# Graph attention on eight cores: six relus of a layer moved from ScalarE to VectorE

## The chip, the cores and the metric

The kernel runs on all 8 cores of one Trainium2 chip. Each core computes one of 8 graphs, and no core speaks to another. The metric is the device time of the slowest core in microseconds. Three runs of the kernel before gave 340.44 us in the median (340.06 to 340.74).

## The reference

A graph has 1024 nodes with 128 features and a 0/1 adjacency matrix. Four blocks follow one another, each as `x = x + block(relu(layernorm(x)), adj)`: three steps of a gated graph network, attention with 8 heads, and two single-head graph attention layers. Only the last two are touched here. Such a layer is, per graph:

```python
Wh  = h @ W
src = Wh @ a[:128, 0]            # one number for a query node
dst = Wh @ a[128:, 0]            # one number for a key node
e = leaky_relu(src[:, None] + dst[None, :], negative_slope=0.2)
scores = where(adj > 0, e, -9e15)
attention = softmax(scores, axis=2)
out = attention @ Wh             # then elu in the first layer, relu in the second
```

## The kernel before

Nodes lie in T = 8 tiles of P = 128. The two graph attention layers are the loop over k (0 and 1; "first" and "second layer" in the text). Each computes the scores transposed, with the keys on the partitions and 512 queries in a row, so a layer has STEPS = 16 steps u: half of the queries `u // 8`, tile of keys `u % 8`. The leaky relu is written as relu((1-0.2)(src + dst)) + 0.2 dst + 0.2 src, where what depends on the query alone is folded into a row that is subtracted. Step u has these parts:

- relu(u), ScalarE, L782: `gy[u % 8] = relu(f1row + column 1 of fcol)`, 128x512 in float32, all in SBUF. It runs RELUS_AHEAD = 4 steps ahead of its use.
- In the ten BANK_STEPS (0 to 4, 6, 8, 10, 12, 14) TensorE adds mask and row in a PSUM bank (gat_scores, L1128 and L1077), and exponent(u) on VectorE (L580) adds bank, column 2 of fcol and relu.
- In the six ROW_STEPS (5, 7, 9, 11, 13, 15) masked_row(u) on VectorE (L590) adds mask, column and row in SBUF (`gw_sum`, two buffers, in the memory of k_rows), one step ahead of its use, and exponent(u) (L576) adds the relu to that.
- exp(u), ScalarE, L814, writes one of four buffers `gp`.
- products(u), TensorE, L1174: 4 blocks of queries times the key tile of Wh, in float32, eight matmul instructions a step, summed over 8 steps in PSUM.

Every engine works its own instructions off in the order written out in the code, and counts semaphores up for the others. VectorE's order in a layer: row_maxima(0 to 4) (L549, TensorE fills its banks), maxima(0); then for each u: masked_row(u+1) if that is a row step (for step 9 it comes only behind exponent(8)), exponent(u), and behind exponent 0, 2 and 3 another row_maxima, behind exponent(4) maxima(1), which makes the row that the second half subtracts. Behind exponent 12, 13 and 14 stands the epilogue of the first half (L601 to L629). Behind the loop follow, in the first layer, the normalisation of the result (L359 to L374), and then the epilogue of the second half.

ScalarE's order: exp(u), at u = 5 a copy top_rows(1) (L787) on which gat_scores(8) waits, relu(u+4), and at u = 0 and 6 a copy save_less_top (L794), which masked_row needs for its half.

TensorE's order: before products(u) it issues the gat_scores of up to u+2, from u = 6 on up to u+4, then waits for exp(u).

Of the kernel before, what the change touches and what calls it, by code (L numbers as in the profile page):

```python
# [8 lines left out]
ALU = mybir.AluOpType  # L9
# [22 lines left out]
YBUFS, GBUFS = 8, 4  # L32
STEPS = 2 * T
RELUS_AHEAD = 4
# [4 lines left out]
ROW_STEPS = (5, 7, 9, 11, 13, 15)  # L39
BANK_STEPS = tuple(u for u in range(STEPS) if u not in ROW_STEPS)  # L40
# [29 lines left out]
def build(nc, x, adj, adj_t, nodemask, gru_pack, late_pack, gat_w, out):  # L70
    with ExitStack() as ctx:
        def sb(name, shape, dt=F32):
            return ctx.enter_context(nc.sbuf_tensor(name, shape, dt))

        def sem(name):
            return ctx.enter_context(nc.semaphore(name))
# [52 lines left out]
        fcol = sb("fcol", [P, T, 3])  # L129
# [4 lines left out]
        halves = (slice(0, HALF), slice(HALF, N))  # L134
# [14 lines left out]
        f1row = qp[:, 0:2, :].rearrange("p a n -> p (a n)").bitcast(F32)  # L149
        gy, gp = work[:, 0:YBUFS, :], work[:, YBUFS:YBUFS + GBUFS, :]  # L150
# [12 lines left out]
        def score_bank(u):  # L163


            n = BANK_STEPS.index(u)
            return (4, 7)[n % 2] if u < T else (4, 7, 5, 6)[n % 4]
# [5 lines left out]
        def sums(k, half):  # L173
# [16 lines left out]
                 "proj_ready part1_ready rest_ready part2_ready part3_ready rows0_in keys0_in rows_in maxpart_ready maxrow_ready rowmax_done "  # L190
                 "slot_ready slot_free v_psum v_ready score_ready prob_ready pv_done pair_saved "
                 "wh_psum wh_ready f2_ready f1_psum f1_ready fcol_saved alone_ready alone_psum alone_saved "
                 "small less_one top_ready top_psum toprow_ready lesstop_psum lesstop_ready wsum_ready gscore_ready relu_ready arg_ready gprob_ready "
                 "gpv_step gout_ready elu_out result_ready mask_in divided ctx_in rcp_ready spread_ready last_divided wo_ready gfold_ready").split()
        S = {n: sem(n) for n in names}
        stage_in = [sem(f"stage_in{k}") for k in range(STAGES)]
# [125 lines left out]
        def _(dve):  # L322
            v = nc.vector
# [220 lines left out]
            for k in range(2):  # L544
# [24 lines left out]
                def exponent(u):  # L569


                    y = gy[:, u % YBUFS, :]
                    if u in ROW_STEPS:
                        dve.wait_ge(S["wsum_ready"], k * len(ROW_STEPS) + ROW_STEPS.index(u) + 1)
                        dve.wait_ge(S["relu_ready"], k * STEPS + u + 1)
                        v.tensor_tensor(y, gw_sum[:, ROW_STEPS.index(u) % 2, :], y, ALU.add).then_inc(S["arg_ready"], 1)  # L576
                        return
                    dve.wait_ge(S["gscore_ready"], k * len(BANK_STEPS) + BANK_STEPS.index(u) + 1)
                    dve.wait_ge(S["relu_ready"], k * STEPS + u + 1)
                    v.scalar_tensor_tensor(out=y, in0=psum[:, score_bank(u), :], scalar=fcol[:, u % T, 2:3], in1=y,  # L580
                                           op0=ALU.add, op1=ALU.add).then_inc(S["arg_ready"], 1)

                def masked_row(u):


                    half, t = u // T, u % T
                    dve.wait_ge(S["lesstop_ready"], 2 * k + half + 1)
                    if u in ROW_STEPS[2:]:
                        dve.wait_ge(S["arg_ready"], k * STEPS + u - 3)
                    v.scalar_tensor_tensor(out=gw_sum[:, ROW_STEPS.index(u) % 2, :], in0=noedge_t[:, t, halves[half]],  # L590
                                           scalar=fcol[:, t, 2:3], in1=less_top[:, half, :],
                                           op0=ALU.add, op1=ALU.add).then_inc(S["wsum_ready"], 1)
# [49 lines left out]
                for u in range(STEPS):  # L642
                    if u + 1 in ROW_STEPS and u != T:
                        masked_row(u + 1)
                    exponent(u)
                    if u == T:
                        masked_row(u + 1)
                    if u in (0, 2, 3):

                        t = TH + 1 + (0, 2, 3).index(u)  # L650
                        dve.wait_ge(S["rowmax_done"], k * T + t - 1)
                        row_maxima(t)
                    elif u == 4:
                        maxima(1)
                    elif u == T + 4:
                        for _ in range(3 if k == 0 else 2):
                            next(first_half, None)
                    elif u in (T + 5, T + 6):
                        next(first_half, None)
# [12 lines left out]
        def _(act):  # L672
            a = nc.scalar

            def turn_in(k, banks=(0, 1), hs=(0, 1)):

                for h in hs:
                    act.wait_ge(S["turned"], 2 * k + h + 1)
                    a.activation(hT[:, h * HALF:(h + 1) * HALF], psum[:, banks[h], :], ACT.Relu).then_inc(S["hT_ready"], 1)
# [74 lines left out]
            for k in range(2):  # L754
                turn_in(2 + k, bank_a[k], (0, 1) if k == 0 else (1,))

                def projected(b):


                    tiles = slice(b * PER_BANK, min((b + 1) * PER_BANK, T))  # L760
                    n = tiles.stop - tiles.start
                    return tiles, psum[:, wh_banks[k][b], 0:n * WEXT].rearrange("p (t c) -> p t c", c=WEXT)

                def columns(b):
                    act.wait_ge(S["wh_psum"], WH_BANKS * k + b + 1)
                    tiles, o = projected(b)
                    a.copy(fcol[:, tiles, :], o[:, :, D:WEXT]).then_inc(S["fcol_saved"], 1)

                def states(b):
                    tiles, o = projected(b)  # L770
                    a.copy(wh[:, tiles, 0:D], o[:, :, 0:D]).then_inc(S["wh_ready"], 1)


                for h in range(2):
                    act.wait_ge(S["f1_psum"], 2 * k + h + 1)
                    a.copy(f1row[:, halves[h]], psum[:, f1_bank[h], :]).then_inc(S["f1_ready"], 1)
                def relu(u):


                    if u >= YBUFS:  # L780
                        act.wait_ge(S["gprob_ready"], k * STEPS + u - YBUFS + 1)
                    a.activation(gy[:, u % YBUFS, :], f1row[:, halves[u // T]], ACT.Relu, bias=fcol[:, u % T, 1:2]  # L782
                                 ).then_inc(S["relu_ready"], 1)

                def top_rows(half):
                    act.wait_ge(S["top_psum"], 2 * k + half + 1)
                    a.copy(top_row[:, halves[half]], psum[0:PARTS, bank_a[k][1], :].bitcast(BF16)[:, 0:HALF]  # L787
                           ).then_inc(S["toprow_ready"], 1)


                def save_less_top(half):

                    act.wait_ge(S["lesstop_psum"], 2 * k + half + 1)
                    a.copy(less_top[:, half, :], psum[:, wh_banks[k][2], :]).then_inc(S["lesstop_ready"], 1)  # L794

                columns(0)
                act.wait_ge(S["f1_ready"], 2 * (k + 1))
                act.wait_ge(S["fcol_saved"], WH_BANKS * k + 1)
                for u in range(2):
                    relu(u)  # L800
                for b in range(1, WH_BANKS):
                    columns(b)
                for b in range(WH_BANKS):
                    states(b)
                act.wait_ge(S["fcol_saved"], WH_BANKS * (k + 1))
                for u in range(2, RELUS_AHEAD - 1):
                    relu(u)
                top_rows(0)
                relu(RELUS_AHEAD - 1)
                for u in range(STEPS):  # L810
                    act.wait_ge(S["arg_ready"], k * STEPS + u + 1)
                    if u >= GBUFS:
                        act.wait_ge(S["gpv_step"], k * STEPS + u - GBUFS + 1)
                    a.activation(gp[:, u % GBUFS, :], gy[:, u % YBUFS, :], ACT.Exp).then_inc(S["gprob_ready"], 1)  # L814
                    if u == TOP_AT:
                        top_rows(1)
                    if u + RELUS_AHEAD < STEPS:
                        relu(u + RELUS_AHEAD)
                    if u in (0, T - 2):
                        save_less_top(u // TH)  # L820
                    if k == 0 and u == T + 5:
                        act.wait_ge(S["gout_ready"], 1)
                        a.activation(gexp[:, 0, :], gup[:, 0, :], ACT.Exp).then_inc(S["elu_out"], 1)
                if k == 0:
                    turn_in(3, bank_a[1], (0,))
                    act.wait_ge(S["gout_ready"], 2)
                    a.activation(gexp[:, 1, :], gup[:, 1, :], ACT.Exp).then_inc(S["elu_out"], 1)
# [407 lines left out]
```

## Time and profile before

| | us |
|---|---|
| median of 3 runs | 340.44 |
| profiled execution, its own time | 339.42 |
| its span on the slowest core (core 0) | 337.4 |
| spans of the 8 cores | 333.5 to 337.4 |
| TensorE busy in it | 295.8 (88%) |
| VectorE busy | 223.9 (66%) |
| ScalarE busy | 156.8 (46%) |

The shares of the span say little on this change, since they mix four blocks. The two graph attention layers take the span from about 256 us to its end. Read them in the timeline of each engine: a row gives the start, the time from the start of its first to the end of its last instruction, the instructions that it merges, and in brackets the idle time in front of it with what ended it. Durations overlap a little: the next instruction of an engine starts before the one ahead has ended, so the cost of one in a full queue is the distance of two starts.

### The profile page before, as it was taken

How to read it: one execution, taken by the hardware profiler on the slowest of the kernel's cores; microseconds unless marked ns; L12 is line 12 of the kernel's file. 1: busy time of each engine (PE TensorE's matmuls, PEld its weight loads, DVE VectorE, ACT ScalarE, POOL GpSimd, SP SyncE). 2: the span in 40 equal slices, each digit the busy share in tenths (PEclk: the TensorE clock that was granted, in tenths of full speed). 3: DMA queues.
4: the chain of work that ended last, by engine and by line, in shares of the span. 5: the costliest groups of instructions: out<-in, count | busy, mean ns of one | idle time of the engine just before them, and what ended most of it. 6: DMA issues, size and time to landing. Idle time of an engine off the chain costs nothing.

```text
span 337.4 us, 4079 instructions; the slowest of 8 cores (333.5 to 337.4 us)
## 1 busy us (share of the span) xinstructions
PE 295.8 (88%) x1425; PEld 134.1 (40%) x1441; DVE 223.9 (66%) x461; ACT 156.8 (46%) x290; POOL 52.7 (16%) x32
## 2 busy tenths in 40 slices
PE   8698999966846499999999899999899989799894
PEld 3343444433511033323332333222475458444674
DVE  2865556478549948826884986432077799848994
ACT  1306343341610035576555655667314778227791
POOL 4106964098200000000000000000023000110000
PEclk9999999999769579999999999999979999899999
DMA  6998030400179700000000000000000000000001
GB/s 188 314 267 242 1 124 0 123 5 0 31 138 121 85 3 0 0 3 0 0 2 2 17 2 0 1 18 16 3 0 0 1 2 0 2 0 0 1 2 62
DMA packets 6099, 14.99 MB, mean 44 GB/s; under 512 B 1456, under 2 KB 1712, under 8 KB 6080
## 3 DMA queue, kind: packets, MB, share of 16 engines
q1 hardware_dynamic: 5984, 14.55, 18.3%
q0 software_dynamic: 96, 0.20, 0.2%
q8 instruction: 11, 0.18, 0.2%
q14 instruction: 8, 0.07, 0.1%
HBM read 10.63 MB, written 0.52 MB: 33 GB/s over the span
## 4 chain that ended last, share of the span: by engine, by line
PE 59%; DVE 18%; issue 9%; ACT 9%; DMA 2%; POOL 1%; SPq 0%; DVEq 0%; ACTq 0%; POOLq 0%
PE banks L1011 9%; PE banks L1000 8%; PE banks L998 7%; PE banks L942 7%; PE banks L882 6%; PE banks L837 3%; PE banks L1080 3%; DVE work L580 2%; PE banks L871 2%; PE banks L892 2%; DVE xn L374 2%; PE banks L894 2%; PE banks L893 2%; PE banks L1019 1%; DMA xs<-in_x 1%
## 5 line engine op out<-in xcount | busy, mean ns | idle before, releaser
L471 DVE CUSTOM_DVE_ANT_0 h_parts<-banks,noedge 128x1024 bf16<-128x1024 f32 x64 | 76.9, 1223 | 19.7 <-PE banks L942 17.3
L740 ACT ACTIVATE work<-banks 128x512 f32<-128x512 f32 x128 | 67.9, 601 | 46.7 <-PE banks L1000 46.5
L942 PE MATMUL banks<-k_rows,q_rows 96*128 96x512 bf16 x128 | 42.0, 422 | 10.1 <-DMA k_rows<-kp 5.6
L1000 PE MATMUL banks<-q_rows,k_rows 99*128 99x512 bf16 x128 | 48.6, 380 | 1.1 <-issue 0.6
L998 PE MATMUL banks<-noedge_t,identb_s 128*128 128x512 bf16 x116 | 44.1, 381 | 1.1 <-ACT work L740 1.1
L290 POOL TENSOR_TENSOR rstd<-var,minus_half 128x4 f32<-128x4 f32 x8 | 8.1, 1018 | 201.0 <-DVE var L368 201.0
L1174 PE MATMUL banks<-wh,work 128*128 128x129 f32 x256 | 33.6, 283 | 3.0 <-ACT work L814 2.9
L304 POOL TENSOR_SCALAR noedge_t<-stage 128x1024 bf16<-128x1024 int32 x8 | 30.1, 3766 | 34.4 <-DMA stage<-in_adj_t 34.0
L1011 PE MATMUL banks<-work,vp 128*32 128x512 f32 x256 | 33.8, 605 | 0.0
L1174 PEld LDWEIGHTS banks<-wh,work 128*128 128x128 f32 x256 | 30.0, 191 | 7.3 <-ACT work L814 5.5
L942 PEld LDWEIGHTS banks<-k_rows,q_rows 96*128 96x128 bf16 x128 | 11.1, 103 | 38.5 <-issue 17.7
L814 ACT ACTIVATE work<-work 128x512 f32<-128x512 f32 x32 | 19.9, 622 | 9.4 <-DVE work L580 6.7
L998 PEld LDWEIGHTS banks<-noedge_t,identb_s 128*128 128x128 bf16 x128 | 12.4, 97 | 27.6 <-ACT work L740 13.4
L882 PE MATMUL banks<-edge,h_parts 128*128 128x512 f16 x96 | 22.2, 379 | 1.0 <-ACT h_parts L693 0.6
L549 DVE CUSTOM_DVE_ANT_0 h_parts<-banks,noedge 128x1024 bf16<-128x1024 f32 x16 | 19.0, 1218 | 5.6 <-PE banks L1080 5.6
L782 ACT ACTIVATE work<-qp,fcol 128x512 f32<-128x512 f32 x32 | 22.6, 711 | 0.2
L837 PE MATMUL banks<-edge 128*128 128x512 f16 x84 | 20.7, 394 | 0.4 <-issue 0.3
L486 DVE RECIPROCAL stage<-banks 128x512 f32<-128x512 f32 x3 | 10.1, 3358 | 13.5 <-PE banks L950 13.5
L1000 PEld LDWEIGHTS banks<-q_rows,k_rows 99*128 99x128 bf16 x128 | 12.6, 98 | 11.6 <-issue 0.3
L580 DVE SCALAR_TENSOR_TENSOR work<-banks,fcol,work 128x512 f32<-128x512 f32 x20 | 14.8, 746 | 3.2 <-PE banks L1077 3.2
L882 PEld LDWEIGHTS banks<-edge,h_parts 128*128 128x128 f16 x96 | 9.1, 98 | 15.8 <-issue 3.4
L740 ACT ACT_TABLE_LOAD x1 | 1.3, 1283 | 29.7 <-PE banks L1000 29.7
(151 smaller groups left out, 358.0 us busy)
## 6 DMA issues: line engine op xcount, KB each, us to landing
stage<-in_adj SPq DMA_DIRECT2D x8, 512.0 KB, 12.2
stage<-in_adj_t SPq DMA_DIRECT2D x8, 512.0 KB, 5.7
q_rows<-qp SPq DMA_DIRECT2D x6, 192.0 KB, 6.5
k_rows<-kp SPq DMA_DIRECT2D x6, 192.0 KB, 12.3
late_s<-in_late_pack SPq DMA_DIRECT2D x1, 898.0 KB, 16.4
gru_s<-in_gru_pack SPq DMA_DIRECT2D x1, 643.0 KB, 7.5
xs<-in_x SPq DMA_DIRECT2D x1, 512.0 KB, 4.7
out<-stage SPq DMA_DIRECT2D x2, 256.0 KB, 2.1
```

The lines of the kernel that those rows point to most:

```text
L304: pool.tensor_scalar(noedge_t[:, t, :], stage[:, k, :], 0.0, NO_EDGE, ALU.is_le, ALU.mult).then_inc(noedge_t_ready, 1)
L471: v.tensor_tensor_reduce(junk[:, n % 2, :], two_banks(bank), noedge[:, t, :], 1.0, LOWEST, ALU.add, ALU.max, rowmax[:, hp, a * T + t:a * T ...
L580: v.scalar_tensor_tensor(out=y, in0=psum[:, score_bank(u), :], scalar=fcol[:, u % T, 2:3], in1=y, op0=ALU.add, op1=ALU.add).then_inc(S["ar ...
L740: a.activation(work[:, n % PROBS, :], psum[:, 4 + n % 3, :], ACT.Exp).then_inc(S["prob_ready"], 1)
L782: a.activation(gy[:, u % YBUFS, :], f1row[:, halves[u // T]], ACT.Relu, bias=fcol[:, u % T, 1:2]).then_inc(S["relu_ready"], 1)
L837: mm(psum[:, bank, :], source[:, 0:P], source[:, 0:HALF], start=True, stop=True)
L882: last = mm(psum[:, 2 + h, :], m[:, s * P:(s + 1) * P], edge01[:, s, halves[h]], start=(m is h_hi and s == 0), stop=(m is h_lo and s == T ...
L942: last = mm(psum[:, bank + h, :], q_rows[0:ROWS, 2 * hp + a, t * P:(t + 1) * P], k_rows[0:ROWS, 2 * hp + a, halves[h]], start=True, stop=True)
L998: mm(psum[:, 4 + n % 3, :], identb_s[:], noedge_t[:, kt, (j % 2) * HALF:(j % 2 + 1) * HALF], start=True, stop=False)
L1000: mm(psum[:, 4 + n % 3, :], k_rows[0:ROWS + PARTS, 2 * hp + j // 2, kt * P:(kt + 1) * P], q_rows[0:ROWS + PARTS, 2 * hp + j // 2, (j % 2) ...
L1011: last = mm(psum[SLOT * j:SLOT * (j + 1), 7, :], vp[:, kt, 2 * hp + j // 2, :], work[:, (4 * n + j) % PROBS, :], start=(kt == 0), stop=(kt ...
L1174: last = mm(o[:, i // 2, i % 2, 0:D + 1], gp[:, u % GBUFS, i * P:(i + 1) * P], wh[:, t, 0:D + 1], start=(t == 0 and i % 2 == 0), stop=(t = ...
```

## The change

In the six row steps the relu leaves ScalarE. VectorE computes it in masked_row(u), just ahead of the sum for that step, as one tensor_scalar with the column added and the maximum with zero taken. A new semaphore rowrelu_ready counts these, and relu_ready now counts only the ten bank steps. For steps 9 to 15 VectorE waits, as ScalarE did, for the exp that read the buffer of `gy` last (step u - 8). ScalarE issues relu(u+4) only where that is a bank step.

```diff
@@ exponent(u), VectorE
                     if u in ROW_STEPS:
                         dve.wait_ge(S["wsum_ready"], k * len(ROW_STEPS) + ROW_STEPS.index(u) + 1)
-                        dve.wait_ge(S["relu_ready"], k * STEPS + u + 1)
+                        dve.wait_ge(S["rowrelu_ready"], k * len(ROW_STEPS) + ROW_STEPS.index(u) + 1)
                         v.tensor_tensor(y, gw_sum[:, ROW_STEPS.index(u) % 2, :], y, ALU.add).then_inc(S["arg_ready"], 1)
                         return
                     dve.wait_ge(S["gscore_ready"], k * len(BANK_STEPS) + BANK_STEPS.index(u) + 1)
-                    dve.wait_ge(S["relu_ready"], k * STEPS + u + 1)
+                    dve.wait_ge(S["relu_ready"], k * len(BANK_STEPS) + BANK_STEPS.index(u) + 1)
@@ masked_row(u), VectorE
                     half, t = u // T, u % T
+                    if u >= YBUFS:
+                        dve.wait_ge(S["gprob_ready"], k * STEPS + u - YBUFS + 1)
+                    v.tensor_scalar(gy[:, u % YBUFS, :], f1row[:, halves[half]], fcol[:, t, 1:2], 0.0, ALU.add, ALU.max
+                                    ).then_inc(S["rowrelu_ready"], 1)
                     dve.wait_ge(S["lesstop_ready"], 2 * k + half + 1)
@@ the loop over u, ScalarE
-                    if u + RELUS_AHEAD < STEPS:
+                    if u + RELUS_AHEAD in BANK_STEPS:
                         relu(u + RELUS_AHEAD)
```

## Rows read from the trace of the kernel before

**Rows 1.** Timeline of VectorE, second layer, from masked_row(5) to exponent(14).
```profile
315.25 0.75 DVE L590 SCALAR_TENSOR_TENSOR k_rows<-noedge_t,fcol,k_rows 128x512 f32<-128x512 bf16 x1
...
317.21 0.16 DVE L563 SCALAR_TENSOR_TENSOR gx<-gx,gm 128x4 f32<-128x4 f32 x1 [0.40 <-DVE gx L560]
...
318.10 0.69 DVE L576 TENSOR_TENSOR work<-k_rows,work 128x512 f32<-128x512 f32 x1
318.71 0.74 DVE L590 SCALAR_TENSOR_TENSOR k_rows<-noedge_t,fcol,k_rows 128x512 f32<-128x512 bf16 x1
319.37 0.74 DVE L580 SCALAR_TENSOR_TENSOR work<-banks,fcol,work 128x512 f32<-128x512 f32 x1
320.03 0.68 DVE L576 TENSOR_TENSOR work<-k_rows,work 128x512 f32<-128x512 f32 x1
321.24 0.75 DVE L580 SCALAR_TENSOR_TENSOR work<-banks,fcol,work 128x512 f32<-128x512 f32 x1 [0.53 <-PE banks L1077]
322.18 0.75 DVE L590 SCALAR_TENSOR_TENSOR k_rows<-noedge_t,fcol,k_rows 128x512 f32<-128x512 bf16 x1 [0.19 <-ACT k_rows L794]
...
327.02 0.75 DVE L610 TENSOR_TENSOR work<-banks,rinv 128x256 f32<-128x256 f32 x2
...
329.56 0.74 DVE L580 SCALAR_TENSOR_TENSOR work<-banks,fcol,work 128x512 f32<-128x512 f32 x1
```

**Rows 2.** Timeline of ScalarE, second layer: exp 4, 5, a relu, exp 6, exp 14.
```profile
316.70 0.63 ACT L814 ACTIVATE work<-work 128x512 f32<-128x512 f32 x1 [1.22 <-DVE work L580]
...
318.82 0.63 ACT L814 ACTIVATE work<-work 128x512 f32<-128x512 f32 x1 [0.88 <-DVE work L576]
...
319.83 0.72 ACT L782 ACTIVATE work<-qp,fcol 128x512 f32<-128x512 f32 x1
320.45 0.61 ACT L814 ACTIVATE work<-work 128x512 f32<-128x512 f32 x1
...
330.34 1.23 ACT L814 ACTIVATE work<-work 128x512 f32<-128x512 f32 x2 [1.29 <-DVE work L580]
```

**Rows 3.** Timeline of TensorE, second layer: products 4, 5, 10 to 13, 14 and 15.
```profile
317.38 1.16 PE L1174 MATMUL banks<-wh,work 128*128 128x129 f32 x8 [0.72 <-ACT work L814]
...
319.51 1.16 PE L1174 MATMUL banks<-wh,work 128*128 128x129 f32 x8 [0.65 <-ACT work L814]
...
327.02 3.84 PE L1174 MATMUL banks<-wh,work 128*128 128x129 f32 x32
331.02 2.05 PE L1174 MATMUL banks<-wh,work 128*128 128x129 f32 x16 [0.16 <-ACT work L814]
```

**Rows 4.** Timeline of VectorE, start of the kernel: two tensor_scalar with constants.
```profile
10.93 0.76 DVE L391 TENSOR_SCALAR work<-xn 128x512 f32<-128x512 f32 x2
```

**Rows 5.** The two of Rows 4 by line (min/median/max ns).
```profile
L391 DVE TENSOR_SCALAR work<-xn x2: 423/424/424, 10.9 to 11.3; 128x512 f32<-128x512 f32 x2
```

**Rows 6.** Timeline of VectorE, first layer: exponent(8), masked_row(9), normalisation.
```profile
277.49 0.75 DVE L580 SCALAR_TENSOR_TENSOR work<-banks,fcol,work 128x512 f32<-128x512 f32 x1 [0.53 <-PE banks L1077]
278.43 0.75 DVE L590 SCALAR_TENSOR_TENSOR k_rows<-noedge_t,fcol,k_rows 128x512 f32<-128x512 bf16 x1 [0.19 <-ACT k_rows L794]
...
290.51 1.11 DVE L374 TENSOR_SCALAR xn<-xs,mv,rstd 128x128 f32<-128x128 f32 x4 [1.16 <-POOL rstd L290]
```

**Rows 7.** Timeline of core 3: first row maximum, products(5), and the last reciprocal.
```profile
253.78 1.22 DVE L549 CUSTOM_DVE_ANT_0 h_parts<-banks,noedge 128x1024 bf16<-128x1024 f32 x1 [2.23 <-PE banks L1080]
...
315.34 2.09 PE L1174 MATMUL banks<-wh,work 128*128 128x129 f32 x8 [0.65 <-ACT work L814]
...
333.19 0.18 DVE L601 RECIPROCAL rinv<-banks 128x4 f32<-128x4 f32 x1 [3.81 <-PE banks L1174]
```

**Rows 8.** The same two of core 5, which kept its clock.
```profile
254.23 1.23 DVE L549 CUSTOM_DVE_ANT_0 h_parts<-banks,noedge 128x1024 bf16<-128x1024 f32 x1 [2.23 <-PE banks L1080]
...
329.36 0.18 DVE L601 RECIPROCAL rinv<-banks 128x4 f32<-128x4 f32 x1 [2.21 <-PE banks L1174]
```

**Rows 9.** Window of core 3 (us, PE, PEld, DVE, ACT, POOL busy, PEclk, DMA share, GB/s).
```profile
316.00:317.00 1.00, 1.00 (x6) 1.00 (x6) 0.55 (x1) 1.00 (x3) 0.00 (x0) 0.50 0.06 16
```

More of the change, by code:

```diff
@@ L192, in build @@
                  "wh_psum wh_ready f2_ready f1_psum f1_ready fcol_saved alone_ready alone_psum alone_saved "
-                 "small less_one top_ready top_psum toprow_ready lesstop_psum lesstop_ready wsum_ready gscore_ready relu_ready arg_ready gprob_ready "
+                 "small less_one top_ready top_psum toprow_ready lesstop_psum lesstop_ready wsum_ready rowrelu_ready gscore_ready relu_ready arg_ready gprob_ready "
                  "gpv_step gout_ready elu_out result_ready mask_in divided ctx_in rcp_ready spread_ready last_divided wo_ready gfold_ready").split()
```

## The prediction

> **What bounds the kernel now.** The page's shares point to TensorE, but an edit is worth what its own stage makes of it, so I read the timelines of the three engines side by side, from 256 us to the end, first the second layer, then the first. What the reader is to see there: in steps 3 to 7 and again in steps 9 to 15 VectorE works without a gap. Its only idle times from exponent(1) to exponent(15) are 0.53 us ahead of exponent(8), 0.19 us ahead of masked_row(9), and 0.40 us inside maxima(1), which the first layer doesn't have [rows 1]. The exps that TensorE waits for are themselves released by VectorE: exp 4, 5 and 14 follow idle times of ScalarE of 1.22, 0.88 and 1.29 us, each ended by exponent of the same step [rows 2], and TensorE then waits 0.72, 0.65 and 0.16 us ahead of products 4, 5 and 14 [rows 3]. In between, from products(5) to products(13), TensorE has no gap; there it is the bound and both others have a little room. So the layer is held in turn by VectorE (up to exponent(5)), TensorE (the middle), and again VectorE (the last pair). ScalarE bounds nothing here by itself, although it is full from exp(5) to exp(11).
>
> **What is removed.** 12 relus, six in each layer. One costs ScalarE 0.62 us in its full queue (319.83 to 320.45) [rows 2]: 12 x 0.62 = 7.4 us of ScalarE. I cost their removal at nothing on the path: exp 5 and 14 started within 0.05 us of the end of their exponent (318.10 + 0.69, 329.56 + 0.74) [rows 1, 2], so no relu stood in their way, and exp 6 to 13 lie under TensorE's full queue. Waits for relu_ready held nobody, since the relus ran four steps ahead.
>
> **What is added.** 12 tensor_scalar on VectorE, 128x512 float32, SBUF to SBUF, one column operand and one constant. The trace has no such instruction, so its cost r (distance of starts in a full queue) comes from neighbours. With two constants: 0.76 us for two with 0.424 us for one, so 0.76 - 0.42 = 0.34, more closely 0.33 us [rows 4, 5]. The column: masked_row and exponent of a bank step, with a column, take 0.66 us from start to start, exponent of a row step, without one, 0.60 (318.10 to 318.71 to 319.37) [rows 1], so 0.06 more. I take r = 0.33 + 0.06 = 0.39 us. Bounds: 0.33 if the column is free, 0.66 if a column makes it as slow as its neighbour with two tensors. I exclude a negative cost, as the instruction is new work on its engine. Against 0.66 speaks the normalisation's tensor_scalar: four of 128 elements with two columns start (1.11 - 0.34) / 3 = 0.26 us apart, 0.34 us being the length of one [rows 6]; without the columns, 2 x 0.06, that is 0.14. From 0.14 for 128 to 0.33 for 512 elements are 0.5 ns an element. Tensor with tensor gives 0.60 for 512 and 0.75 - 0.42 = 0.33 for 256, 0.42 being the length of one [rows 1], 1.05 ns an element. So the form with columns keeps the fast rate, and r is nearest to 0.39.
>
> The waits added on VectorE (exp of step u - 8) were met long before; the wait ahead of exponent(u) for the relu is met, since masked_row lies between. Behind a waiting VectorE all later exponents queue, and exp and products behind those. No DMA and no work of SP or GpSimd moves; GpSimd has nothing in these stretches.
>
> **The sum, second layer.** "Shift" is the delay against the kernel before.
> 1. relu(5) stands ahead of masked_row(5) in a queue without gaps [rows 1]: exponent(4) shifts by r = 0.39. With it shift exp 4, maxima(1), exponent(5), exp(5) and products(5), since each of them waits for the one ahead [rows 2, 3].
> 2. relu(7) shifts exponent 6 and 7 by 2r = 0.78. exponent(7) would leave VectorE free at 320.63 + 0.78 = 321.41. exponent(8) waits for gat_scores(8), which stands behind products(5) in TensorE's queue: 321.24 + 0.39 = 321.63. Shift 0.39; the second relu is hidden in the 0.61 us between 320.63 and 321.24.
> 3. relu(9) stands behind exponent(8): masked_row(9) can start at 321.63 + 0.66 + 0.39 = 322.68. It also waits for ScalarE's copy. exponent(6) ends at 319.37 + 0.74 + 0.78 = 320.89, so exp(6) starts at 320.92 instead of 320.45, and the copy behind it shifts by 0.47: 322.18 + 0.47 = 322.65. The later one holds: 322.68, a shift of 0.50. The 0.19 us of idle time is used up here.
> 4. relu 11, 13 and 15 meet a queue without gaps: exponent 14 and 15 shift by 0.50 + 3 x 0.39 = 1.67 us.
> 5. TensorE's queue has shifted by 0.39 (step 1): products(13) ends at 327.02 + 3.84 + 0.39 = 331.25. exp(14) starts at 330.34 + 1.67 = 332.01 and products(14) at 331.02 + 1.67 = 332.69. So the loop ends 1.67 us later, and the epilogue behind it too.
>
> **First layer.** The same waits stand at the same places, 0.53 and 0.19 us [rows 6], and the steps give the same: 0.39, 0.39, 0.50, then 3 x 0.39. Behind exponent(15) VectorE goes straight on to the statistics and, after GpSimd, to the normalised rows at 290.51 [rows 6], for which TensorE waits. All of it shifts by 1.67 us.
>
> Sum: 2 x 1.67 = 3.34 us. The profiled execution took 339.42 us, which becomes 342.76. It lies 1.02 us below the median of the runs shown, and the same shift on the median gives 343.78; I forecast 343.8. By the bounds of r: with 0.33 step 3 gives 0.38 and the layer 0.38 + 0.99 = 1.37, in all 343.2. With 0.66 step 2 gives 2 x 0.66 - 0.61 = 0.71, step 3 321.24 + 0.71 + 0.66 + 0.66 - 322.18 = 1.09, the layer 1.09 + 1.98 = 3.07, in all 346.6.
>
> **Rivals.**
> Faster: ScalarE sets the pace. For it speaks that ScalarE has no gap from exp(5) to exp(11) and that a relu moved saves 0.62 us there and costs only 0.39 elsewhere. If TensorE's waits ahead of products 4, 5 and 14, in sum 1.53 us [rows 3], came from relus in ScalarE's queue, they would go in both layers: 340.4 - 3.1 = 337.4. It decides from the point at which an exp starts later than its argument is there while TensorE is idle. Against it: the idle times of ScalarE ahead of these very exps [rows 2].
> The Trainium skill speaks for this rival: its page "ScalarE: Activation LUTs", section "Rules for kernel authors", assigns relu, max and add to VectorE and not to ScalarE. The trace agrees on the price of the operation itself (0.39 worked out against 0.62), but the rule looks at one operation and not at which engine the stage waits for.
>
> No change: the relus vanish in VectorE's gaps. These are 0.53 + 0.19 us, with 0.4 in maxima(1), for 2.34 us of new work in each layer, so two or three of six would have to cost nothing at all and the rest still less than r. Time 340 to 341.
>
> Whole length: if each new instruction held VectorE for its full length, 0.42 + 0.06 = 0.48, step 3 gives 321.24 + 0.48 + 0.66 + 0.48 - 322.18 = 0.68, the layer 0.68 + 1.44 = 2.12, the time 344.7. Against it: instructions of 0.74 to 0.75 us start 0.66 apart [rows 1].
> The page "VectorE: DVE Perf Modes" of the Trainium skill, section "The DRAIN you can't avoid", has the next operation start only when the pipeline is empty, which is this rival; the starts in this trace come about 0.08 us earlier than that.
>
> Clock: TensorE's granted clock falls. On core 3 it fell from 1.00 to 0.50 (2.4 to 1.2 GHz) just behind the two waits ahead of products 4 and 5 of the second layer; products(5) took 2.09 us in place of 1.16 [rows 3, 7, 9]. From the first row maximum to the last reciprocal core 3 took 79.41 us and core 5, with the clock kept and the same waits, 75.13: 4.28 us [rows 7, 8]. Core 3 was early and so did not set the time. The change lengthens the first of these waits from 0.72 to 1.11 us, in both layers. If a late core falls in one layer, TensorE is the bound there and hides the later relus: that layer costs 4.28 + 0.39 in place of 1.67, the time is 343.8 + 3.0 = 346.8.
>
> **How the numbers follow.** Forecast 58%. Clock on a late core 20%. Whole length 8%, slow rate (r = 0.66) 4%. No change 6%, faster 4%. The range runs from 342.4 to 347.0: below from 343.2, less 0.4 for the spread of the runs and 0.4 for the idle time in maxima(1), which could go with the new timing; above from the clock's case. It leaves out the 10% of the last two rivals. A measurement of this kernel can tell about 0.2% (0.7 us) from no change: slower 0.90, same 0.06, faster 0.04.
>
> **What would show it.** The new line has 12 tensor_scalar of about 0.48 us, 0.39 apart from the next start; ScalarE's relu 20 instead of 32. VectorE's wait ahead of exponent(8) falls from 0.53 to about 0.2 and the one ahead of masked_row(9) to nothing. TensorE's wait ahead of products(4) grows to 1.1 us, and ahead of products(14) to 1.4 us (332.69 - 331.25), in the second layer. Each layer is 1.67 us longer between its first row maximum and its last exponent. The forecast is wrong if the wait ahead of products(14) doesn't grow, if r isn't near 0.39, or if the clock falls in rows where it didn't.

## The result and the profile after

The changed kernel takes 343.02 us in the median of 20 runs, against 340.71 us for the kernel before in 20 runs beside it: a ratio of 1.0065 (1.0045 to 1.0085), 2.2 us slower. A second comparison, in the experiments below, gave 1.0095 (1.0074 to 1.0116), 3.2 us. The forecast was 343.8, in a range from 342.4 to 347.0; from the median of 340.44 us that it started from, that is 3.34 us slower. A few executions, one of the 20 of the changed kernel, ran with the cores of a die at a lower granted clock throughout; ratios and means leave them out.

The profiled execution took 342.12 us, 2.70 us more than the one before, with a span of 340.2 us on its slowest core, now core 4 (337.4 us before, on core 0). Its two layers lie as follows. Timeline of VectorE on core 4, the first row maximum of the first layer, the first normalised rows, and the reciprocals that end both layers:

```profile
256.78 1.22 DVE L549 CUSTOM_DVE_ANT_0 h_parts<-banks,noedge 128x1024 bf16<-128x1024 f32 x1 [2.23 <-PE banks L1084]
...
292.15 1.11 DVE L374 TENSOR_SCALAR xn<-xs,mv,rstd 128x128 f32<-128x128 f32 x4 [1.16 <-POOL rstd L290]
293.18 0.18 DVE L605 RECIPROCAL rinv<-banks 128x4 f32<-128x4 f32 x1
...
336.05 0.18 DVE L605 RECIPROCAL rinv<-banks 128x4 f32<-128x4 f32 x1 [2.21 <-PE banks L1178]
```

The first layer, from the first row to the second reciprocal, takes 293.18 - 256.78 = 36.40 us. On every core of the kernel before it took 34.68 to 34.70 us. On core 5 it ran from 254.23 us [rows 8] to this row:

```profile
288.91 0.17 DVE L601 RECIPROCAL rinv<-banks 128x4 f32<-128x4 f32 x1
```

This length is a much finer measure than the time of the kernel, since it doesn't contain the stages ahead, and repeats to a few hundredths of a microsecond as long as the clock stays up in it. I use it for all kernels below: T1 for the first layer, T2 from there to the reciprocal that ends the second. A stretch in which TensorE's granted clock stands at 0.50 in place of 1.00 is called a dip below. Some cores have a short one just behind the first layer, others one of 7 to 10 us in the middle of a layer, behind the waits ahead of products 4 and 5. Before: T1 34.69, T2 40.45 to 40.49, together 75.15 us (75.13 to 75.18) on the four cores whose granted clock stayed at 1.00. After: 36.39 and 41.83, together 78.22 us (core 0).

The new instructions in the second layer, timeline of VectorE on core 4, which answers to [rows 1]:

```profile
316.85 0.48 DVE L589 TENSOR_SCALAR work<-qp,fcol 128x512 f32<-128x512 f32 x1
317.25 0.75 DVE L594 SCALAR_TENSOR_TENSOR k_rows<-noedge_t,fcol,k_rows 128x512 f32<-128x512 bf16 x1
317.91 0.75 DVE L580 SCALAR_TENSOR_TENSOR work<-banks,fcol,work 128x512 f32<-128x512 f32 x1
318.57 0.16 DVE L559 TENSOR_SCALAR gm<-mf 128x4 f32<-128x4 f32 x1
318.64 0.15 DVE L560 SCALAR_TENSOR_TENSOR gx<-mf,fcol 128x4 f32<-128x4 f32 x1
318.84 0.16 DVE L563 SCALAR_TENSOR_TENSOR gx<-gx,gm 128x4 f32<-128x4 f32 x1
...
322.06 0.68 DVE L576 TENSOR_TENSOR work<-k_rows,work 128x512 f32<-128x512 f32 x1
322.87 0.75 DVE L580 SCALAR_TENSOR_TENSOR work<-banks,fcol,work 128x512 f32<-128x512 f32 x1
323.54 0.48 DVE L589 TENSOR_SCALAR work<-qp,fcol 128x512 f32<-128x512 f32 x1
323.93 0.75 DVE L594 SCALAR_TENSOR_TENSOR k_rows<-noedge_t,fcol,k_rows 128x512 f32<-128x512 bf16 x1
```

The relu stands 0.40 us ahead of what follows it and is 0.48 us long. The gap ahead of exponent(8), 0.61 us before counted from when exponent(7) leaves VectorE free (0.60 us behind its start), is 322.87 - 322.06 - 0.60 = 0.21 us. The gap ahead of masked_row(9) is gone. So is the idle time of 0.40 us inside maxima(1) (L560 to L563), which the forecast had left standing. The two relu groups over both layers, by line and shape (ScalarE, VectorE):

```profile
L786 ACT ACTIVATE work<-qp,fcol 128x512 f32<-128x512 f32 x20 | 14.1, 714 | 0.2
...
L589 DVE TENSOR_SCALAR work<-qp,fcol 128x512 f32<-128x512 f32 x12 | 5.8, 480 | 0.0
```

TensorE in the second layer, products 4, 5, 10 to 13, and 14 and 15, answering to [rows 3]:

```profile
319.37 1.16 PE L1178 MATMUL banks<-wh,work 128*128 128x129 f32 x8 [1.11 <-ACT work L818]
...
321.14 1.16 PE L1178 MATMUL banks<-wh,work 128*128 128x129 f32 x8 [0.30 <-ACT work L818]
...
328.65 4.14 PE L1178 MATMUL banks<-wh,work 128*128 128x129 f32 x32
333.96 2.05 PE L1178 MATMUL banks<-wh,work 128*128 128x129 f32 x16 [1.16 <-ACT work L818]
```

The wait ahead of products(4) is 1.11 us as forecast, the one ahead of products(5) fell from 0.65 to 0.30 (the idle time of maxima(1) again), and the one ahead of products(14) grew from 0.16 to 1.16 us. Products 10 to 13 take 4.14 us where they took 3.84 [rows 3]: a wait of 0.2 to 0.3 us now stands inside this row, ahead of products(13). The first layer shows it by itself (TensorE, core 4, products 13, then 14 and 15):

```profile
286.78 1.16 PE L1178 MATMUL banks<-wh,work 128*128 128x129 f32 x8 [0.24 <-ACT work L818]
...
289.11 2.36 PE L1178 MATMUL banks<-wh,work 128*128 128x129 f32 x16 [1.17 <-ACT work L818]
```

In front of exp 14 ScalarE now idles 1.69 us where it was 1.29 [rows 2]; it is released by VectorE:

```profile
333.28 1.23 ACT L818 ACTIVATE work<-work 128x512 f32<-128x512 f32 x2 [1.69 <-DVE work L580]
```

### The profile page after: what moved, and what is told of

It is laid out like the page before. It is cut to its first block, busy times and chain, and to the rows that moved or that the text cites. A ratio compares the mean times of both kernels' runs of the same rounds, so it can differ in the third digit from the quotient of the medians.

```text
span 340.2 us, 4079 instructions; the slowest of 8 cores (337.3 to 340.2 us)
## 1 busy us (share of the span) xinstructions
PE 299.1 (88%) x1425; PEld 134.3 (39%) x1441; DVE 225.7 (66%) x473; ACT 150.2 (44%) x278; POOL 52.0 (15%) x32
## 4 chain that ended last, share of the span: by engine, by line
PE 61%; DVE 18%; issue 10%; ACT 6%; DMA 2%; POOL 1%; SPq 0%; DVEq 0%; ACTq 0%
PE banks L1015 9%; PE banks L1004 8%; PE banks L1002 7%; PE banks L946 7%; PE banks L886 6%; PE banks L841 5%; PE banks L875 3%; DVE work L580 3%; PE banks L1084 2%; PE banks L896 2%; DVE xn L374 2%; PE banks L898 2%; PE banks L897 2%; DVE h_parts L549 1%; DMA xs<-in_x 1%
## 5 line engine op out<-in xcount | busy, mean ns | idle before, releaser
L946 PE MATMUL banks<-k_rows,q_rows 96*128 96x512 bf16 x128 | 43.2, 436 | 8.8 <-DMA k_rows<-kp 5.6
L304 POOL TENSOR_SCALAR noedge_t<-stage 128x1024 bf16<-128x1024 int32 x8 | 29.4, 3680 | 35.9 <-DMA stage<-in_adj_t 35.5
L841 PE MATMUL banks<-edge 128*128 128x512 f16 x84 | 22.7, 423 | 0.4 <-issue 0.3
L875 PE MATMUL banks<-hT,gru_s 128*128 128x512 f32 x24 | 12.9, 674 | 1.9 <-ACT q_rows L691 1.9
```

Source lines behind the costliest of these rows:

```text
L304: pool.tensor_scalar(noedge_t[:, t, :], stage[:, k, :], 0.0, NO_EDGE, ALU.is_le, ALU.mult).then_inc(noedge_t_ready, 1)
L841: mm(psum[:, bank, :], source[:, 0:P], source[:, 0:HALF], start=True, stop=True)
L875: mm(psum[:, 4 + 2 * gate + h, :], whh_s[:, gate * D:(gate + 1) * D], hT[:, halves[h]], start=True, stop=False)
L946: last = mm(psum[:, bank + h, :], q_rows[0:ROWS, 2 * hp + a, t * P:(t + 1) * P], k_rows[0:ROWS, 2 * hp + a, halves[h]], start=True, stop=True)
```

## The experiments

**A. ScalarE freed, VectorE not loaded (no_row_relu).** The theory says that VectorE's queue holds the layer, the rival that ScalarE sets its pace. Edit, against the changed kernel:

```diff
-                    v.tensor_scalar(gy[:, u % YBUFS, :], f1row[:, halves[half]], fcol[:, t, 1:2], 0.0, ALU.add, ALU.max
-                                    ).then_inc(S["rowrelu_ready"], 1)
...
-                        dve.wait_ge(S["rowrelu_ready"], k * len(ROW_STEPS) + ROW_STEPS.index(u) + 1)
-                        v.tensor_tensor(y, gw_sum[:, ROW_STEPS.index(u) % 2, :], y, ALU.add).then_inc(S["arg_ready"], 1)
+                        v.tensor_tensor(y, gw_sum[:, ROW_STEPS.index(u) % 2, :], f1row[:, halves[u // T]], ALU.add).then_inc(S["arg_ready"], 1)
```

> The relus of steps 5, 7, 9, 11, 13 and 15 are computed by no engine: exponent of a row step adds the unactivated row f1row instead, so these steps' weights are not the reference's. ScalarE is as free as in the change, VectorE as loaded as before. Measure: VectorE's time from its first row maximum of the first layer to the last reciprocal of the second, on a core whose clock stayed at 1.00 in both layers; 75.15 us before, 78.22 us with the change. If VectorE's queue holds the stage: 75.1 us, nothing gained by a free ScalarE. If ScalarE set the pace: down to 72.1 us (TensorE's waits of 1.5 us in each layer would go).

Timeline of VectorE, core 0, first row maximum and the two reciprocals:

```profile
256.76 1.22 DVE L549 CUSTOM_DVE_ANT_0 h_parts<-banks,noedge 128x1024 bf16<-128x1024 f32 x1 [2.23 <-PE banks L1081]
...
291.40 0.17 DVE L602 RECIPROCAL rinv<-banks 128x4 f32<-128x4 f32 x1
...
331.48 0.18 DVE L602 RECIPROCAL rinv<-banks 128x4 f32<-128x4 f32 x1 [2.21 <-PE banks L1175]
```

T1 is 34.64, against 34.69 before: six relus less on ScalarE gain 0.05 us there, and TensorE's waits ahead of products 4 and 5 of this layer are what they were, 0.72 and 0.29 us. T2 is 40.08, 0.4 less; that is the idle time in maxima(1), which is gone here too (experiment F shows that it needs no relu to go). The rival falls. But the ratio was 0.9937 (0.9904 to 0.9969), 2.1 us for 0.45 us of stage. That was not expected and led to experiments D to F.

**B. Three relus early, or three late.** The changed kernel, with only the steps in `VECTOR_RELUS` on VectorE and the others on ScalarE again:

```diff
+VECTOR_RELUS = (5, 7, 9)      # early_only;  (11, 13, 15): late_only;  (7,): only_seven
...
+                    if u in VECTOR_RELUS:
...
-                    if u + RELUS_AHEAD in BANK_STEPS:
+                    if u + RELUS_AHEAD in SCALAR_RELUS:
```

> Only the relus of steps 5, 7 and 9 go to VectorE. Same measure. The gaps ahead of exponent 8 and masked_row(9) cover 0.4 + 0.28 of 3 x 0.395 us: first layer 34.69 + 0.50 = 35.2, second 40.45 + 0.50 = 40.95, or 40.6 if the 0.40 us idle time inside maxima(1) is gone as it was with the change. If every added relu counted in full: 35.9 and 41.6.

> Only the relus of steps 11, 13 and 15 go to VectorE; those of 5, 7 and 9 stay on ScalarE. Same measure. If VectorE has no gap there, each costs its 0.395 us: first layer 34.69 + 1.19 = 35.88, second 40.45 + 1.19 = 41.64, both 77.5 us. If such a relu is hidden (TensorE bound in the middle): 75.2 to 75.9.

VectorE's timeline, core 2 of early_only, then core 0 of late_only:

```profile
255.80 1.22 DVE L551 CUSTOM_DVE_ANT_0 h_parts<-banks,noedge 128x1024 bf16<-128x1024 f32 x1 [2.23 <-PE banks L1090]
...
291.00 0.17 DVE L611 RECIPROCAL rinv<-banks 128x4 f32<-128x4 f32 x1
...
331.62 0.18 DVE L611 RECIPROCAL rinv<-banks 128x4 f32<-128x4 f32 x1 [2.21 <-PE banks L1184]
```

```profile
252.91 1.22 DVE L551 CUSTOM_DVE_ANT_0 h_parts<-banks,noedge 128x1024 bf16<-128x1024 f32 x1 [2.34 <-PE banks L1090]
...
288.79 0.17 DVE L611 RECIPROCAL rinv<-banks 128x4 f32<-128x4 f32 x1
...
330.09 0.18 DVE L611 RECIPROCAL rinv<-banks 128x4 f32<-128x4 f32 x1 [2.21 <-PE banks L1184]
```

Early: T1 35.20, T2 40.62. Late: T1 35.88, T2 41.30. T1 is what was expected in both, to 0.01 us (35.19 to 35.20 on seven cores of early_only, 35.87 to 35.88 on all of late_only): three early relus cost 0.51 us a layer, three late ones 1.19 = 3 x 0.397. Together that makes 0.51 + 1.19 = 1.70, the 1.70 us of the whole change. T2 is the shorter of the two values for early, and for late 0.34 us below the one expected, since the idle time in maxima(1) is gone in both. The kernels' times didn't follow: 1.0019 (0.9985 to 1.0053) and 0.9998 (0.9969 to 1.0028), though the two layers are 0.67 and 2.04 us longer. In their profiled executions 4 of the 8 cores of early_only had a dip in the middle of a layer, at 2.5 to 3.5 us each, and none of late_only; in the kernel before 2 of 8 had one [rows 7, 9]. Experiment D takes this up.

**C. Each relu twice, and one alone.**

```diff
+                    v.tensor_scalar(second_copy[:, ROW_STEPS.index(u), :], f1row[:, halves[half]], fcol[:, t, 1:2], 0.0, ALU.add, ALU.max)
                     v.tensor_scalar(gy[:, u % YBUFS, :], f1row[:, halves[half]], fcol[:, t, 1:2], 0.0, ALU.add, ALU.max
                                     ).then_inc(S["rowrelu_ready"], 1)
```

> The change with each of the six relus computed twice on VectorE, first to an unused buffer. The covers are used up by the first copy, so nearly all of the second counts. By the steps of the prediction with 0.395 us: exponent(8) shifts by 4 x 0.395 - 0.61 = 0.97, masked_row(9) by 1.48, the layer by 1.48 + 6 x 0.395 = 3.85 against before: first layer 38.5, second 43.95 to 44.3, both 82.5 to 82.9 us. If the change's cost were something else than VectorE's time (a wait, the clock): about 78.2.

VectorE's timeline, core 0 of relu_twice:

```profile
254.69 1.22 DVE L550 CUSTOM_DVE_ANT_0 h_parts<-banks,noedge 128x1024 bf16<-128x1024 f32 x1 [2.23 <-PE banks L1086]
...
293.23 0.17 DVE L607 RECIPROCAL rinv<-banks 128x4 f32<-128x4 f32 x1
...
337.21 0.18 DVE L607 RECIPROCAL rinv<-banks 128x4 f32<-128x4 f32 x1 [2.21 <-PE banks L1180]
```

T1 38.54, T2 43.98, together 82.52, 7.37 us more than before; the ratio 1.0192 (1.0136 to 1.0247), 4.6 to 8.4 us, holds that. The same steps, with 0.395 us for a relu and no other new number, give 38.54 and, without the idle time, 43.95. The cost is VectorE's time, and what covers it are the gaps ahead of exponent(8) and masked_row(9) and nothing else.

The other end, one relu in the gap:

> Only the relu of step 7 goes to VectorE. By step 2 of the prediction it lies in the gap of 0.61 us ahead of exponent(8) and costs next to nothing: first layer 34.69 to 34.75 us, second 40.45, or 40.05 if the 0.40 us idle time in maxima(1) is gone with the shifted instructions. If a relu on VectorE always counted in full: 35.1 and 40.85 (40.45). Ratio 1.000, or 0.995 if the idle time goes, as in before_shift.

Timeline of VectorE, core 4 of only_seven, second layer, from exponent(5) to masked_row(9):

```profile
318.06 0.69 DVE L581 TENSOR_TENSOR work<-k_rows,work 128x512 f32<-128x512 f32 x1
318.67 0.48 DVE L595 TENSOR_SCALAR work<-qp,fcol 128x512 f32<-128x512 f32 x1
...
320.39 0.68 DVE L581 TENSOR_TENSOR work<-k_rows,work 128x512 f32<-128x512 f32 x1
321.20 0.75 DVE L585 SCALAR_TENSOR_TENSOR work<-banks,fcol,work 128x512 f32<-128x512 f32 x1
322.25 0.75 DVE L600 SCALAR_TENSOR_TENSOR k_rows<-noedge_t,fcol,k_rows 128x512 f32<-128x512 bf16 x1 [0.30 <-ACT k_rows L804]
```

T1 is 34.79 to 34.81 on all cores, 0.11 us more than before, where a full relu is 0.40; up to 34.75 was expected. exponent(8) didn't move against exponent(5) (321.20 - 318.06 = 3.14 us, as 321.24 - 318.10 in [rows 1]): the relu is hidden there. The 0.11 us come with masked_row(9), whose wait for ScalarE's copy grew from 0.19 to 0.30 us, as exp(6) and the copy behind it were released later. T2 without a dip is 40.22, with the idle time in maxima(1) gone, and no core had a dip in the middle of a layer. The ratio, 0.9952 (0.993 to 0.9975), is that of F, where the idle time goes too.

**D. The change again, and the clock.** 

> The change itself, once more, beside the other three. Ratio to the kernel before 1.0065 as first measured (1.0045 to 1.0085). From the first row maximum to the last reciprocal 78.2 us on cores whose clock stayed.

The ratio was 1.0095 (1.0074 to 1.0116), and core 5, with the clock kept, took 78.19 us, the same length. So the stage is fixed to 0.03 us and the kernel's time isn't. Cores begin the two layers at different times, 253.2 to 256.8 us into the span in the changed kernel; what differs between them inside the layers is TensorE's granted clock. In the changed kernel it fell on core 7 behind the wait of 1.11 us, in the first layer. Timeline of TensorE and a window of that core (us, PE, PEld, DVE, ACT, POOL busy, PEclk, DMA share, GB/s):

```profile
273.92 1.16 PE L1178 MATMUL banks<-wh,work 128*128 128x129 f32 x8 [1.11 <-ACT work L818]
...
275.69 2.04 PE L1178 MATMUL banks<-wh,work 128*128 128x129 f32 x8 [0.29 <-ACT work L818]
```

```profile
277.00:278.00 1.00, 1.00 (x5) 0.46 (x3) 0.29 (x1) 0.97 (x2) 0.00 (x0) 0.50 0.00 0
```

At 0.50, 1.2 of 2.4 GHz, products(5) took 2.04 us in place of 1.16. T1 was 37.69 on this core, 1.3 us more than on cores that kept the clock. Such a dip in the middle of a layer had 2 of 8 cores in the kernel before (T2 44.72 and 43.17, so 4.2 and 2.7 us each, both in the second layer), 5 of 8 in the changed one (four in the first layer with 1.2 to 1.7 us, one in the second with 3.0 us) and 2 of 8 in change_again (1.3 us in the first layer, 2.9 us in the second). Where the clock stood at 0.50 for 10 us in the second layer, the dip added 4.2 us in the kernel before and 2.9 to 3.0 with the change. That fits the forecast's account of a dip, in which a slow TensorE covers VectorE's later relus.

Counted by the two waits ahead of products 4 and 5, over all kernels without idle matmuls (relu_twice has further dips at other places):

| waits in us | layers | with such a dip |
|---|---|---|
| 0.72 and 0.65 (second layer of the kernel before) | 8 | 2 |
| 0.72 and 0.30 (its first layer; both layers of late_only, only_seven, no_row_relu and before_shift of F) | 72 | 0 |
| 1.11 and 0.30 (the change twice, early_only) | 48 | 11 |
| 1.51 and 0.30 (relu_twice) | 16 | 4 |

The executions that weren't profiled agree, as far as a core's mean granted clock over its whole span tells: it was below 0.938 in 19 of 152 core records of the changed kernel, 9 of 48 of change_again, 26 of 80 of early_only, and 20 of 184 of the kernel before beside change_again, but in none of the 336 of late_only, only_seven, no_row_relu and before_shift. That the change makes dips more frequent than in the kernel before isn't shown by these numbers.

**E. Both kernels without those dips.** TensorE gets idle matmuls, whose results nobody reads, into a free bank, in its waits ahead of products 4 and 5, 2 and 1 for the kernel before, 4 and 1 for the changed one:

```diff
+                    if u == 4:
+                        pe.wait_ge(S["rowmax_done"], (k + 1) * T)
+                        keep_warm(4, f2_bank[0])
+                    if u == 5:
+                        keep_warm(1, f2_bank[0])
                     pe.wait_ge(S["gprob_ready"], k * STEPS + u + 1)
```

> The kernel before with 2 idle matmuls of 0.25 us ahead of products(4) and 1 ahead of products(5) in both layers, in waits of 0.72 and 0.30 to 0.65 us, into a bank that is free there. If the dips of the clock in the middle of a layer come from these waits, none of the 8 cores shows one (2 of 8 did before), cores need 75.15 to 76.3 us for the two layers, and the slowest core gains: ratio 0.993 to 0.998. If dips don't hang on it, or don't set the time: ratio 1.000 within its interval.

> The change with 4 idle matmuls ahead of products(4) (a wait of 1.11 us) and 1 ahead of products(5) (0.30 us). No dips in the middle of a layer (5 of 8 cores had one in the change), two layers in 78.2 to 79.3 us. If dips in the kernel before hid a part of the change's cost, then with them away in both kernels the difference to before_warm is the whole clean 3.07 us (0.9%) on the slowest core, more than the 2.2 us of the change against the kernel before. If the 0.9 us have another cause, the difference stays near 2.2 us.

Timeline of TensorE, core 3 of change_warm, second layer: the added matmuls (L841) with products 4 and 5:

```profile
317.01 1.04 PE L841 MATMUL banks<-edge 128*128 128x512 f16 x4
318.19 1.16 PE L1183 MATMUL banks<-wh,work 128*128 128x129 f32 x8
319.28 0.39 PE L1153 MATMUL banks<-identb_s,top_parts 128*3 128x128 bf16 x4
319.60 0.39 PE L841 MATMUL banks<-edge 128*128 128x512 f16 x1
319.96 1.16 PE L1183 MATMUL banks<-wh,work 128*128 128x129 f32 x8
```

No core of either kernel had a dip in the middle of a layer (0 of 16), and no core record of the two was below 0.938 (0 of 128). The two layers took 75.14 to 75.16 us without any dip in before_warm and 78.18 to 78.21 in change_warm, and 1.0 to 1.1 us more on cores with a short dip behind the first layer, as in the kernel before on cores 0 and 4. Ratios to the kernel before: 0.9971 (0.9946 to 0.9995) and 1.0068 (1.0047 to 1.0089). Over the runs of each the slowest core's span was 337.7 and 340.7 us in the mean, the mean core's 335.3 and 338.4: 3.0 and 3.1 us apart, the clean length's 3.02 to 3.07. With the dips gone, the slowest core pays what the stage costs.

The same means for the kernel before and change_again, run beside these two with their dips, are 338.9 and 341.8 us for the slowest core, 336.3 and 339.2 for the mean one. So the idle matmuls took 1.2 us off the slowest core before and 1.1 with the change, and the dips hid 0.1 of 3.0 us here. The 2.2 us of the first comparison are not explained by this experiment: the comparison beside it, with the dips in both kernels, already gave 3.2.

**F. The idle time in maxima(1).** The kernel before with three tiny copies at the head of each layer, where VectorE waits 2.2 us anyway:

```diff
+                for i in range(3):
+                    v.tensor_copy(spare[:, 3 * k + i, :], ident_s[:, 0:8])
                 dve.wait_ge(S["f2_ready"], 2 * (k + 1))
```

> The kernel before with three tiny copies on VectorE (128x8) at the head of each layer, while it is idle, so that its later instructions lie elsewhere in its stream. If the 0.40 us idle time inside maxima(1) of the second layer is a matter of where the instructions lie, it goes: second layer 40.45 to 40.05 us, both 74.75, TensorE's wait ahead of products(5) 0.65 to 0.30 us. If then also the dips of that place go, as with no_row_relu, the ratio is 0.994 to 0.997, and ScalarE's freed time had no part in that gain. If the idle time belongs to the computation: 75.15 us, 0.40 us still there, ratio 1.000.

Timeline of VectorE, then of TensorE, core 1 of before_shift, second layer:

```profile
314.59 0.15 DVE L561 SCALAR_TENSOR_TENSOR gx<-mf,fcol 128x4 f32<-128x4 f32 x1
314.79 0.16 DVE L564 SCALAR_TENSOR_TENSOR gx<-gx,gm 128x4 f32<-128x4 f32 x1
```

```profile
315.32 1.16 PE L1177 MATMUL banks<-wh,work 128*128 128x129 f32 x8 [0.72 <-ACT work L817]
...
317.09 1.16 PE L1177 MATMUL banks<-wh,work 128*128 128x129 f32 x8 [0.30 <-ACT work L817]
```

The idle time is gone with no work of the stage changed, and the wait ahead of products(5) is 0.30 us. The core without a dip (core 4, 254.25 to 329.05 us) took 74.80 us, 0.35 less. No core had a dip in the middle; seven had the short one behind the first layer. The ratio is 0.9954 (0.9931 to 0.9976). That accounts for most of the gain of no_row_relu.

The two edits to the kernel before together:

> The kernel before with both: the idle matmuls of before_warm and the tiny copies of before_shift. If the two act on different things: 74.75 us for the two layers plus 1.0 to 1.1 where the clock dips behind the first layer, no dips in the middle; ratio 0.993 to 0.996. If both work by the same dips alone: no better than before_shift, 0.9954.

74.80 us without a dip, none in the middle, the ratio 0.9952 (0.9928 to 0.9976): no more than before_shift alone. Both ratios expected allow 0.9952, so it doesn't tell them apart; that the idle matmuls have nothing left to do once the wait is short rests on before_shift, which had no dip in the middle on any core without them.

## Why the forecast held, and where it was off

The direction, the place and the main mechanism came out: VectorE's queue holds the first layer's end and the second's, and new work in it counts except in two gaps. Two of its steps missed. The 2.2 us of the first comparison are also a third less than the 3.34 forecast, and only 0.27 us of that is a term that the stage shows to be off, the rest is open; the median stayed in the range, whose lower end allowed for the spread of the runs and for the idle time going. Point by point:

- Cost of one relu, 0.39: measured 0.395 (0.48 long). The row of two tensor_scalar with constants plus 0.06 for a column was the right construction; neither bound was near. Against the rival of the whole length: had each held the engine for 0.48 us, T1 would have grown by 2.12, not by 1.70. The section "The DRAIN you can't avoid" of the Trainium skill's page "VectorE: DVE Perf Modes" has the next operation wait until the pipeline is empty, and one that isn't held start earlier. It is not to be read here as one length per instruction: 0.48 us long, 0.40 apart is what the rows show. The same page, section "The perf-mode tier table (the rule you actually need)", gives float32 tensor_scalar from SBUF twice the rate of an operation with two tensors. The trace agrees on the direction, 0.40 us against 0.60 without and 0.66 with a column, for whole instructions; twice the rate is what the forecast's estimates of 0.5 and 1.05 ns an element come to.
- Steps 1 to 4, first layer: forecast 1.67, measured 1.70 to 1.71. The parts were tested one by one: 0.50 for the early three (0.51), 1.17 for the late three (1.19), the relu of step 7 nearly free ahead of exponent(8) (0.11 alone).
- Second layer: forecast 1.67, measured 1.37 (41.83 against 40.45 to 40.49). This term failed. I took the 0.40 us of idle time in maxima(1) as part of the stage and kept it in the sum, though the range allowed for its going; it went with the changed instruction stream, as it does when three unrelated copies a layer are added. The clean sum is 3.07, not 3.34 us, and 340.44 + 3.07 = 343.5.
- Step 5 failed too. It let TensorE run to the end of products(13) without a wait, 0.39 us late, and so forecast 1.44 us ahead of products(14) in the second layer. Measured were 1.16 us. The rest stands ahead of products(13), which now waits for exp(13): products 10 to 13 take 0.30 us more. The idle time that went is not the reason, as the first layer, which had none, has the same wait, 0.24 us ahead of products(13). The steps had VectorE 0.50 + 2 x 0.39 = 1.28 us late by exponent(13) and never held that against TensorE's queue. The time of the layer isn't touched by it, since exp(14) sets the end either way.
- ScalarE as the pace: excluded by experiment A, 0.05 us a layer. The rule of the Trainium skill's page "ScalarE: Activation LUTs", section "Rules for kernel authors" (relu, max and add on VectorE), is right on the single instruction, 0.40 against 0.62 us, and was a loss here, since the engine that it loads is the one that the stage waits for.
- The clock. The forecast called it a sign of being wrong if the clock fell in rows where it didn't before, and it did: on four cores in the first layer, where no core of the kernel before had a dip. Its price for a dip, 3.0 us over the forecast if it struck one layer, held in the second layer (3.0 and 2.9); in the first it was 1.2 to 1.7. No such core set the time of the profiled execution: core 4 had only the short dip behind the first layer, as core 0 in the kernel before. Core 4 took 79.27 us for the two layers and core 0 76.26, 3.0 us apart, and their spans are 2.8 us apart.
- From the clean 3.07 us to the time: 2.2 us (1.5 to 2.9) in the first comparison and 3.2 (2.5 to 4.0) in the second. The second holds 3.07, and so does the difference of 3.0 us in experiment E. Why the first came out lower stays open. The two intervals overlap, and that the dips of the kernel before did it isn't shown: where both kernels ran beside their versions without dips, these hid 0.1 us.

## What to carry to other kernels

Before moving work to the engine on which it is cheaper, look at which engine releases the waits: in a queue without gaps each moved instruction costs its distance of starts (here 0.40 of 0.48 us), less the gaps that stand behind it and no others. Then look at every later wait for the engine that falls behind, not only at the last. Measure such an edit from one event to another inside the stage, on cores whose clock stayed; that repeated to a few hundredths of a microsecond here. The time of the slowest core spread by several tenths of a per cent, and it takes in other things that an edit moves: late_only made the stage 2.04 us longer and came out at 0.9998, having lost the dips in the middle of a layer, which in experiment E were worth 1.2 us on the slowest core of the kernel before. And when a small edit moves the time by more than its stage, compare the idle times that it didn't touch.

## What the runs showed of the hardware

- VectorE idled 0.40 us between two dependent instructions of 128x4 in the kernel before, on all 8 cores and at the same instruction of the second layer. before_warm, which leaves VectorE's code as it was, kept it, with 0.42 us. It was in none of the kernels that change VectorE's code ahead of that place: by relus, by six tiny copies (before_shift), or, in no_row_relu, by its semaphore waits alone. An edit that adds nothing but copies while VectorE is idle saved 0.35 us of the stage, so where the instructions lie in the stream seems to decide. By which mechanism stays open.
- before_shift, which takes that idle time away, gained 1.6 us of the kernel's time (0.9954). With the idle time TensorE waits 0.72 and 0.65 us within 3 us, and 2 of 8 cores lost the clock for 7 and 10 us; with 0.72 and 0.30 us no core did in four kernels (0 of 32 cores). With 1.11 and 0.30 us 11 of 24 cores did, in three profiled executions.
- Neither of the two kernels compared is the best of those run: the kernel before with six tiny copies is at 0.9954 (0.9931 to 0.9976), with the relu of step 7 alone moved at 0.9952 (0.993 to 0.9975), and these can't be told apart.
